# w_out in half-size pieces, and its work at other places of a unit, in a fused SSM and ternary-weight FFN kernel

## The edit

w_out comes in 128 pieces of 512 KB for each pass, into two buffers in turn, and a load waits for the use of the piece two before it. A unit with sums takes two pieces at each of its three places. A unit with items takes three or four half items: one or two at place 0, one at place 1, one at place 2. On ScalarE sign(j+1, 0) goes ahead of the SiLU of the unit before, place 0 stays after that SiLU, place 1 stays after "y", and place 2 goes from behind the second SiLU to the end of the unit, behind "u" and sign(j+1, 3). VectorE's additions and GpSimd's combinations move with them. GpSimd forms the combinations that read the first half of QW first, and ScalarE may overwrite that half after them (cmbA).

```diff
@@ -175,7 +175,7 @@
     BS1 = [f32(41472 + 1024 * k, 1024) for k in range(2)]
     BY, BU, BG = (f32(43520 + 1024 * k, 1024) for k in range(3))
     H2 = b16(46592, 2048)
-    WRAW = f32(47616, 2048)
+    WRAW = [f32(47616 + 1024 * k, 1024) for k in range(2)]
     QW = f16(49664, 2048)
     SGW = f16(50688, 1024)
     CMB = f8(51200, 3584)
@@ -196,21 +196,21 @@
     XO = {1: 0, 2: 1, 7: 2, 4: 3, 5: 4, 6: 5, 3: 6}
 
     NABS = 128
-    NWA = 64
+    NWA = 128
     ITEMS = 64
 
-    def wpos(j, pos):
+    def wpos(j, place):
 
         if j < 22:
-            k = j * 3 + pos
-            return ("sum", k) if k < NWA else None
-        if j >= 23 and pos != 1:
-            first = [k for k in range(ITEMS) if 23 + k * 40 // ITEMS == j]
-            n = 0 if pos == 0 else 1
-            return ("item", first[n]) if n < len(first) else None
-        return None
-
-    WPLACES = [(j, p) for j in range(UN) for p in range(3) if wpos(j, p)]
+            first = j * 6 + place * 2
+            return [("sum", k) for k in range(first, min(first + 2, NWA))]
+        if 23 <= j < 63:
+            lo, hi = (j - 23) * NWA // 40, (j - 22) * NWA // 40
+            cut = [lo, hi - 2, hi - 1, hi]
+            return [("item", k) for k in range(cut[place], cut[place + 1])]
+        return []
+
+    WORDER = [one for j in range(UN) for place in range(3) for one in wpos(j, place)]
 
 
     def sync_program(s):
@@ -237,9 +237,12 @@
                     *landed(f"d_w{n % 3}", "w", n))
 
         def woload(i):
-            kind, k = wpos(*WPLACES[i])
-            s.dma_start(out=WRAW, in_=wo_h[k // 2][:, (k % 2) * 2048:(k % 2 + 1) * 2048]).then_inc(
-                *landed("d_wo", "wo", kind, k))
+            if i < len(WORDER):
+                kind, k = WORDER[i]
+                if i >= 2:
+                    s.wait_ge(*when("wused", *WORDER[i - 2]))
+                s.dma_start(out=WRAW[i % 2], in_=wo_h[k // 4][:, (k % 4) * 1024:(k % 4 + 1) * 1024]).then_inc(
+                    *landed(f"d_wo{i % 2}", "wo", kind, k))
 
 
         s.wait_ge(*when("H", 3, 1))
@@ -249,17 +252,20 @@
         s.wait_ge(*when("abs", NABS - 1))
         s.wait_ge(*when("abs", NABS - 2))
         woload(0)
-        i = 1
+        woload(1)
+        i = 2
         for j in range(-1, UN - 1):
             for qd in range(4):
-                if j >= 0 and qd < 3 and wpos(j, qd):
-                    kind, k = wpos(j, qd)
-                    if i < len(WPLACES):
-                        s.wait_ge(*when("wused", kind, k))
+                if j >= 0 and qd == 1:
+                    for _ in wpos(j, 0) + wpos(j, 1):
                         woload(i)
-                    i += 1
+                        i += 1
                 s.wait_ge(*when("sg", 4 * (j + 1) + qd))
                 wgload(4 * (j + 1) + qd + 3)
+            if j >= 0:
+                for _ in wpos(j, 2):
+                    woload(i)
+                    i += 1
 
         def wbload(n):
             kq, du = n % 8 // 2, n % 2
@@ -347,16 +353,16 @@
 
             q11, q12, q21, q22 = (QW[:, 512 * i:512 * (i + 1)] for i in range(4))
             cm = [CMB[:, 512 * i:512 * (i + 1)] for i in range(7)]
-            g.wait_ge(*when("wadd", k, 1))
+            g.wait_ge(*when("wadd", 2 * k + 1))
             if k:
                 g.wait_ge(*when("wc", k - 1))
             g.tensor_copy(cm[0], q11, saturate=False).then_inc(*did("pool"))
+            g.tensor_tensor(cm[4], q12, q11, OP.subtract, saturate=False).then_inc(*did("pool"))
+            g.tensor_tensor(cm[3], q22, q12, OP.subtract, saturate=False).then_inc(*did("pool", "cmbA", k))
+            g.wait_ge(*own("pool"))
+            g.tensor_tensor(cm[5], q22, cm[4], OP.subtract, saturate=False).then_inc(*did("pool"))
             g.tensor_copy(cm[1], q21, saturate=False).then_inc(*did("pool"))
             g.tensor_copy(cm[2], q22, saturate=False).then_inc(*did("pool"))
-            g.tensor_tensor(cm[3], q22, q12, OP.subtract, saturate=False).then_inc(*did("pool"))
-            g.tensor_tensor(cm[4], q12, q11, OP.subtract, saturate=False).then_inc(*did("pool"))
-            g.wait_ge(*own("pool"))
-            g.tensor_tensor(cm[5], q22, cm[4], OP.subtract, saturate=False).then_inc(*did("pool"))
             g.wait_ge(*own("pool"))
             g.tensor_tensor(cm[6], q21, cm[5], OP.subtract, saturate=False).then_inc(*did("pool", "cmb", k))
             g.wait_ge(*own("pool"))
@@ -368,17 +374,21 @@
             g.dma_start(out=h2st[h][:, :, j, :], in_=H2[:, h * 1024:(h + 1) * 1024].rearrange(
                 "p (u t) -> p u t", u=2)).then_inc(*landed(f"d_h2{h}", "h2st", j, h))
 
+        def combine_at(j, place):
+            for kind, k in wpos(j, place):
+                if kind == "item" and k % 2:
+                    combine(k // 2)
+
         for j in range(UN + 1):
-            if j < UN and wpos(j, 0) and wpos(j, 0)[0] == "item" and j == 23:
-                pass
-            if j:
+            if j:
+                combine_at(j - 1, 2)
                 h2store(j - 1, 0)
-            if j < UN and wpos(j, 0) and wpos(j, 0)[0] == "item":
-                combine(wpos(j, 0)[1])
+            if j < UN:
+                combine_at(j, 0)
             if j:
                 h2store(j - 1, 1)
-            if j < UN and wpos(j, 2) and wpos(j, 2)[0] == "item":
-                combine(wpos(j, 2)[1])
+            if j < UN:
+                combine_at(j, 1)
 
         for c in range(NC):
             for i in range(4):
@@ -504,29 +514,24 @@
                 a.wait_ge(*when("qa", n - 2))
             a.activation(SGN[n % 2], RAW[n % 3], AF.Sign, bias=th).then_inc(*did("act", "sg", n))
 
-        def wplace(j, pos):
-
-            if not wpos(j, pos):
-                return
-            kind, k = wpos(j, pos)
-            a.wait_ge(*when("wo", kind, k))
-            if kind == "sum":
-                a.activation(WRAW, WRAW, AF.Abs, accum_out=slots[:, k:k + 1]).then_inc(
-                    *did("act", "wused", kind, k))
-                return
-            if k == 0:
-                a.wait_ge(*when("thw"))
-            else:
-                a.wait_ge(*when("cmb", k - 1))
-            for half in range(2):
-                part = WRAW[:, half * 1024:(half + 1) * 1024]
-                a.activation(QW[:, half * 1024:(half + 1) * 1024], part, AF.Sign, bias=nthw).then_inc(*did("act"))
-                if half:
-                    a.wait_ge(*when("wadd", k, 0))
-                elif k:
-                    a.wait_ge(*when("wadd", k - 1, 1))
-                a.activation(SGW, part, AF.Sign, bias=thw).then_inc(*did("act", "wsg", k, half))
-            C.at["wused", kind, k] = C.at["wsg", k, 1]
+        def wplace(j, place):
+
+            for kind, k in wpos(j, place):
+                raw = WRAW[WORDER.index((kind, k)) % 2]
+                a.wait_ge(*when("wo", kind, k))
+                if kind == "sum":
+                    a.activation(raw, raw, AF.Abs, accum_out=slots[:, k:k + 1]).then_inc(
+                        *did("act", "wused", kind, k))
+                    continue
+                half = k % 2
+                if k == 0:
+                    a.wait_ge(*when("thw"))
+                if k >= 2:
+                    a.wait_ge(*when("cmb" if half else "cmbA", k // 2 - 1))
+                a.activation(QW[:, half * 1024:(half + 1) * 1024], raw, AF.Sign, bias=nthw).then_inc(*did("act"))
+                if k:
+                    a.wait_ge(*when("wadd", k - 1))
+                a.activation(SGW, raw, AF.Sign, bias=thw).then_inc(*did("act", "wused", kind, k))
 
         for qd in range(4):
             sign(0, qd)
@@ -538,13 +543,13 @@
                 if j == 0:
                     a.wait_ge(*when("wsum"))
                 a.activation(BS1[j % 2], pair(j % 2), AF.Copy).then_inc(*did("act", "s1", j))
+            sign(j + 1, 0)
             if j:
                 a.wait_ge(*when("g12", j - 1))
                 a.activation(BG, BG, AF.Silu).then_inc(*did("act", "silu12", j - 1))
             if j == UN:
                 break
             wplace(j, 0)
-            sign(j + 1, 0)
             a.wait_ge(*when("mm", j, 6))
             if j:
                 a.wait_ge(*when("h2", j - 1, 0))
@@ -553,13 +558,13 @@
             sign(j + 1, 1)
             a.wait_ge(*when("g11", j))
             a.activation(BS1[j % 2], BS1[j % 2], AF.Silu).then_inc(*did("act", "silu11", j))
-            wplace(j, 2)
             sign(j + 1, 2)
             a.wait_ge(*when("mm", j, 5))
             if j:
                 a.wait_ge(*when("h2", j - 1, 1))
             a.activation(BU, pair(j % 2), AF.Copy).then_inc(*did("act", "u", j))
             sign(j + 1, 3)
+            wplace(j, 2)
 
 
         def s2rep(c):
@@ -980,14 +985,12 @@
                 v.wait_ge(*when("mm", j - 2, 3))
             v.tensor_tensor(SS4[j % 2], SX12, SS2, OP.subtract).then_inc(*did("vec", "S4", j))
 
-        def wadd(j, pos):
-            if not wpos(j, pos) or wpos(j, pos)[0] != "item":
```

(15 more changed lines are left out.)

## The program it belongs to

```python
def _act_quant(a):
    scale = QB / jnp.clip(jnp.max(jnp.abs(a), axis=-1, keepdims=True), 1e-05)
    q = jnp.clip(jnp.round(a * scale), -QB, QB) / scale
...
def _weight_quant(w):
    s = jnp.clip(jnp.mean(jnp.abs(w)), 1e-05)
    q = jnp.clip(jnp.round(w / s), -1.0, 1.0) * s
...
h = _rmsnorm(x, norm_w)
gv = _bitlinear(h, w_gv)                 # w_gv [16384, 2048]
value, gate = jnp.split(gv, 2, axis=-1)
h = value * jax.nn.silu(gate)
h = _bitlinear(h, w_out)                 # w_out [2048, 8192]
return residual + h
```

## Baseline

| | before |
|---|---|
| median of the runs, us | 3505.73 |
| the runs, us | 3504.39 to 3652.49 |
| the profiled execution's own time, us | 3512.47 |
| span of its slowest core in the profile, us | 3510.9 |
| TensorE matmul busy | 2670.6 us, 76% |
| VectorE busy | 2188.6 us, 62% |
| ScalarE busy | 1728.5 us, 49% |
| GpSimd busy | 892.9 us, 25% |
| loads of w_out | 128 of 1024.0 KB, 6.1 us to landing |
| loads of w_gv in this stage | 256 of 512.0 KB, 5.0 us to landing |

### Its profile

How to read it: one execution, slowest core, us unless ns; L and a number is a source line. 1 busy time by engine, 2 the same in 40 slices (tenths; PEclk the granted TensorE clock), 3 DMA queues, 4 the chain that set the end, 5 groups by cost and what they waited for, 6 DMA issues and landing times.

```text
span 3510.9 us, 36753 instructions; the slowest of 8 cores (3497.2 to 3510.9 us)
## 1 busy us (share of the span) xinstructions
PE 2670.6 (76%) x11800; PEld 1199.9 (34%) x11812; DVE 2188.6 (62%) x2392; ACT 1728.5 (49%) x1706; POOL 892.9 (25%) x724
## 2 busy tenths in 40 slices
PE   2444441588888898888888888888859997988986
PEld 1222220233333343333333333333324443433432
DVE  1744563355555566776767677767766785775854
ACT  4455445766666656666666666666621112121121
POOL 2224320000000005555555655555500000000000
PEclk9676675799999999999999999999979999999998
DMA  9889888755555544454454444544355547565462
GB/s 259 263 273 309 269 267 268 249 196 198 193 196 199 197 161 156 162 174 159 166 174 162 168 161 164 173 158 170 135 192 188 190 172 247 198 218 209 173 240 90
DMA packets 118653, 692.82 MB, mean 197 GB/s; under 512 B 15040, under 2 KB 15296, under 8 KB 68672
## 3 DMA queue, kind: packets, MB, share of 16 engines
q1 hardware_dynamic: 96336, 577.22, 49.0%
q0 software_dynamic: 22128, 113.26, 9.3%
HBM read 598.15 MB, written 96.47 MB: 198 GB/s over the span
## 4 chain that ended last, share of the span: by engine, by line
PE 28%; DVE 23%; ACT 16%; DMA 13%; issue 11%; POOL 8%; SPq 1%; DVEq 1%; ACTq 1%; POOLq 0%
PE ps L757 14%; PE ps L692 11%; DMA arena<-wg 5%; ACT arena L505 4%; ACT arena L502 3%; DMA arena<-wcs 3%; DMA arena<-wo 3%; ACT arena L528 2%; ACT arena L523 2%; ACT arena L561 2%; DMA out<-arena 2%; DVE arena L1009 1%; DVE arena L966 1%; POOL arena L356 1%; PE ps L659 1%
## 5 line engine op out<-in xcount | busy, mean ns | idle before, releaser
L692 PE MATMUL ps<-arena 128*128 128x512 f16 x7168 | 1636.0, 392 | 280.9 <-ACT arena L561 274.1
L692 PEld LDWEIGHTS ps<-arena 128*128 128x128 f16 x7168 | 715.5, 100 | 1200.6 <-issue 415.7
L757 PE MATMUL ps<-arena 128*128 128x512 fp8e4 x3584 | 793.9, 384 | 102.1 <-DMA arena<-wcs 50.8
L757 PEld LDWEIGHTS ps<-arena 128*128 128x128 f16 x3584 | 351.2, 99 | 546.9 <-issue 142.3
L966 DVE TENSOR_TENSOR arena<-arena 128x1024 f16<-128x1024 f16 x256 | 227.0, 887 | 347.6 <-ACT arena L505 347.5
L575 ACT ACTIVATE arena<-arena 128x2048 f16<-128x2048 f32 x64 | 122.2, 1910 | 537.9 <-DVE arena L1101 537.9
L368 POOL DMA_DIRECT2D h2sp<-arena x128 | 92.3, 721 | 1092.7 <-DVE arena L1017 1036.7
L1141 DVE TENSOR_TENSOR arena<-arena,ps 128x1024 f32<-128x1024 f32 x192 | 234.5, 1221 | 172.7 <-PE ps L757 161.4
L397 ACT ACTIVATE arena<-arena 128x2048 f32<-128x2048 f32 x128 | 243.9, 1907 | 119.0 <-DMA arena<-wg 119.0
L502 ACT ACTIVATE arena<-arena 128x1024 f16<-128x1024 f32 x256 | 290.4, 1134 | 11.2 <-PE ps L692 6.7
L505 ACT ACTIVATE arena<-arena 128x1024 f16<-128x1024 f32 x256 | 290.3, 1134 | 0.0
(11 more groups left out here) (154 smaller groups left out, 2804.3 us busy)
## 6 DMA issues: line engine op xcount, KB each, us to landing
arena<-wg SPq DMA_DIRECT2D x128, 1024.0 KB, 7.7
arena<-wg SPq DMA_DIRECT2D x256, 512.0 KB, 5.0
arena<-wo SPq DMA_DIRECT2D x128, 1024.0 KB, 6.1
arena<-wcs SPq DMA_DIRECT2D x64, 1792.0 KB, 12.3
h2sp<-arena POOLq DMA_DIRECT2D x128, 256.0 KB, 3.3
arena<-h2sp SPq DMA_DIRECT2D x64, 512.0 KB, 13.2
wcs<-arena POOLq DMA_DIRECT2D x64, 448.0 KB, 2.9
x1sp<-arena POOLq DMA_DIRECT2D x16, 1024.0 KB, 12.6
```

The lines of the kernel that those rows point to most:

```text
L692: r = t.matmul(dst[:, u * 512:(u + 1) * 512], lhs(j, p)[:, kt * 128:(kt + 1) * 128], operand(OPS[p], u)[:, kt * 512:(kt + 1) * 512], start ...
L757: r = t.matmul(dst[:, u * 512:(u + 1) * 512], x_[:, (mm * 2 + u) * 128:(mm * 2 + u + 1) * 128], WB[n % 2][:, mm, OPS[p], :], start=(mm == ...
```

## On the chip

Faster: a run takes 6.4% less time than it did.

The changed kernel takes 3289.34 us (median of 5 runs, 3280.76 to 3450.83) against 3509.01 us for the kernel before (median of 5 runs): ratio 0.9358, 95% interval 0.9343 to 0.9372, so 6.4% faster. The long runs of both kernels (3436 us and above after, 3652 us before), those of the experiments like them, and the profiled execution of one experiment, the order alone, were disturbed on some cores: medians count such runs, ratios and rows leave them out, so a ratio is not just one median over the other. The profiled execution has a span of 3279.2 us on its slowest core.

A forecast was written before the change was run, and what follows sets the result against it. The prediction took the order of ScalarE's work ahead of "u" to bound the gate and value stage; 75 us (sums) plus 100 us (items) of TensorE idle off 3505.7 us gave about 3330 us, range 3260 to 3430.

The forecast's parts named there:

- What bounds the stage: Gate and value stage: order of ScalarE's work sets the pace; 274.1 of TensorE's 280.9 idle us end with eviction "u".
- The idle time that comes back: TensorE's idle time in the gate and value stage: 175 us was to come off 3505.7.
- 75 us in the units with sums: 22 units with sums: some 80 us idle on TensorE, nearly all to come back, 75.
- 100 in those with items: 40 units with items: some 180 us idle on TensorE, of which 100 to come back.
- the prediction's own step: Units with items: from 29.8 us a unit to about 2.5 us above the pure matmul time of 24.33.
- The sum: Whole kernel: 3505.7 less 175 us of returning TensorE idle time is about 3330 us.
- less work ahead of "u": ScalarE in each unit: place 2 moves behind "u", so less work stands ahead of that eviction.
- the two buffers: Units with sums: with two buffers ScalarE's waits for a load, 116.9 us, should mostly go.
- The strongest way to the other side: Place 0, items: half item waits for whole combination, delaying VectorE and "u" 3 us on 40 units; 3550 us, no own chance.

## Looking back

### Why the prediction was right in its sum, and where its steps missed

**The main cause.** TensorE waited in each unit for "u", the last eviction that ScalarE makes in it. The change shortened what ScalarE passes through ahead of "u": TensorE's idle time in the stage fell from 280.9 to 108.8 us, and with fewer waits the busy time of its matmuls fell from 1636.0 to 1581.8 us, 226.3 us in all. That took three parts: the new order of ScalarE's work, w_out's work in halves with two buffers, and GpSimd's early release of the first half of QW, the ternary tile of w_out. Most of the gain comes only with all of them together; the units with sums (where ScalarE sums the absolute values of w_out) took 615.0 us before, those with items (where w_out is made ternary) 1196.4:

| parts of the change | time over before | sums, us | items, us |
|---|---|---|---|
| order alone | 0.9989 | not shown | not shown |
| order and release | 0.9883 | 578.0 | 1200.0 |
| halves, buffers and release | 1.0064 | 673.1 | 1188.0 |
| order, halves and buffers | 0.9888 | 535.6 | 1257.3 |
| all | 0.9358 | 530.3 | 1067.5 |

**What bounds the stage: right.** The prediction said that the order of ScalarE's work and not an engine's busy time sets the pace, by 274.1 of 280.9 idle us of TensorE that ended with "u". The variants bear it out: 99.2 of 108.8 us in the changed kernel, 210.7 of 218.2 with the last of w_out's three places in a unit put back ahead of "u", 260.2 of 268.8 with the release taken back, and at the least 219.1 of 256.3 with the order and the release but whole pieces. ScalarE's and VectorE's busy time stayed within 3% of before in all this.

**The idle time that comes back: right in total, partly by luck.** Forecast were 75 us in the units with sums and 100 in those with items, 175 in all; 172.1 came. As stretch less TensorE's busy time it was 60.8 in the units with sums and 110.9 in those with items, and the two misses cancel. The 100 also doesn't follow from the prediction's own step: from 29.8 us a unit to 2.5 us above the pure matmul time of 24.33 are 3.0 us, or 119 over 40 units. That step was met: 1067.5 us over 40 units is 26.7, and the items' stretch is 128.9 us shorter, some of it by the clock.

**The term that was left out: the clock.** The sum had no term for matmuls at the lower clock, and what the clock gave back, 54.2 us, is more than the 41 us by which 3330 lies above the 3289 measured. In the changed kernel, behind a wait of 5.36 us, TensorE's weight loads start 0.43 us apart, at a granted clock of 0.53 for 3.9 us (the lower of its two levels, 1.2 GHz, for most of it), and later 0.217 us a matmul (24.33 / 112). The wait's length does not tell it all: behind one of 2.23 us the granted clock was 0.70 for 2.3 us, behind one of 2.34 us it was 1.00. In the stage about 328 matmuls started 0.43 us behind the one before in the kernel before, and about 108 after; 220 fewer at 0.21 us each are 46 of the 54.2 us of busy time that went. The granted clock rose from 0.95 to 1.00 in the sums and from 0.92 to 0.97 in the items. The Trainium skill, "TensorE: Matmul & The Clock Gate", section "Wait — 56ns, not 53.3ns?", gives 426.7 ns from start to start for 512 columns while the array is cold and 215.7 once it is warm; the trace agrees, with 0.43 and 0.217. The rows for this were at hand: the busy time a unit in the windows of before was above 24.33 us: 524.35 / 2299 x 112 = 25.5 with sums, 339.71 / 1501 x 112 = 25.3 with items.

**Why the sums got faster: half seen.** The prediction put it down to less work ahead of "u" and to the two buffers, which should mostly end ScalarE's 116.9 us of waits for loads of w_out. The place behind "u" has its part: with it put back alone the sums took 570.6 us (615.0 before, 530.3 changed). The waits for loads did not mostly end: 99.8 us stayed, though they cost little where they fall, as TensorE's whole wait for "u" in the sums was 16.9 us. The pieces and buffers matter only with the new order: with it and 1 MB pieces in one buffer the sums took 578.0 us and the waits for loads were 166.6, so they are worth 47.7 us there, but with the old order they made the sums 58.1 us longer than before. What the prediction didn't speak of is one sign of w_gv that moved ahead of the first SiLU, into a wait of 96.4 us for a VectorE product, which ended. With that sign alone put back the sums took 617.7 us, as before the change, and the kernel 3397.92 us.

**Why the items got faster: half seen.** "Less work ahead of u" with the third place at the end of the unit is right as a condition: with that place put back the items took 1160.2 us and the kernel 3469.96. As the cause by itself it fails, as the order alone left the kernel's time where it was. With whole items, even with the order and the release, the items took 1200.0 us against 1196.4 before: VectorE waited in order for an item's two signs, its later product came late, and the second SiLU waited 241.3 us for it (23.3 us in the changed kernel). With halves, VectorE's wait for w_out's signs is 63.6 us and not 167.7.

**The strongest way to the other side was a real one, by a shorter path.** It was that a half item waits for a whole combination, that VectorE waits in order behind it and so brings its product g11, the second SiLU and "u" later, 3 us in each of 40 units, with 3550 us as its time. The early release is what keeps it away: with the release taken back alone, ScalarE waited 402.5 us for GpSimd and the items took 1257.3 us, 190 us more than with it and 60.9 more than before the change, 1.5 us a unit; the kernel took 3482.99 us. The wait stood on ScalarE itself: the second SiLU waited only 38.2 us for g11. The prediction weighed this chance without asking which line of the change acts against it. What is left of the wait shows once in five units, where TensorE still stands still for about 6 us.

### What to carry to other kernels

Where four engines work in order on one unit and none is full, list what stands ahead of the instruction that the bottleneck waits for, waits included, and put independent work into the waits of the same engine rather than behind them; a wait that hardly reaches that instruction costs little (here 99.8 us for loads left TensorE 16.9 us of waits). Work cut into halves helped here only where what it needs was also released in halves, so try such parts together before one is thrown out: here the order alone measured 0.9989, the halves and their release alone 1.0064, and all of it 0.9358. When idle time of TensorE is to go, add to the sum what its matmuls lose to the lower clock behind each wait; here it was 54.2 us beside 172.1 us.

### What the runs showed of the hardware

TensorE's lower clock behind a wait shows in the rows. Timeline of the changed kernel, matmuls and weight loads behind a wait of 5.36 us (lines of the same kind in between left out):

```profile
1897.10 8.21 PE L697 MATMUL ps<-arena 128*128 128x512 f16 x29 [5.36 <-ACT arena L565]
1897.48 0.15 PEld L697 LDWEIGHTS ps<-arena 128*128 128x128 f16 x1 [0.28 <-issue]
1897.91 0.15 PEld L697 LDWEIGHTS ps<-arena 128*128 128x128 f16 x1 [0.28 <-issue]
...
1900.83 4.20 PEld L697 LDWEIGHTS ps<-arena 128*128 128x128 f16 x20 [0.22 <-issue]
```

Loads start 0.43 us apart (the lower level, 1.2 GHz) until 1900.8, then 4.20 / 20 = 0.21 us apart (2.4 GHz). Over the kernels of this study the busy time of the 7168 matmuls goes down with the idle time, though not in step: 1657.9 us at 302.3 us of idle, 1636.0 at 280.9, 1615.2 at 268.8, 1630.0 at 256.3, 1612.9 at 218.2, 1619.1 at 183.9, 1581.8 at 108.8.

VectorE's operations were longer while GpSimd worked. In the changed kernel the same minimum over 128x2048 bf16 (L1037) took 2.17 us while GpSimd ran its combination and 1.22 us when it didn't:

```profile
1803.64 2.13 POOL L361 TENSOR_TENSOR arena<-arena 128x512 fp8e4<-128x512 f16 x1
1804.68 2.17 DVE L1037 TENSOR_TENSOR arena<-arena 128x2048 bf16<-128x2048 bf16 x1
...
1831.20 1.22 DVE L1037 TENSOR_TENSOR arena<-arena 128x2048 bf16<-128x2048 bf16 x1
```

GpSimd's L361 took 2.13 us there and 1.15 us elsewhere. The Trainium skill, "GPSIMD Engine Reference", section "1. Specifications", says that GpSimd shares its on-chip memory interfaces with VectorE, with contention when VectorE's instruction has two inputs there; the two durations agree. So when GpSimd's work moves, VectorE's durations move with it: with the order and the release but whole items, where VectorE's product for the second SiLU came late, this operation took 2.17 us on average in the units with items, beside 1.79 in the changed kernel.
